# Weighted values of a small linear attention summed by TensorE on their way through the transposes

### What does this kernel compute?

```python
k = (src @ Wk_w.T + Wk_b).reshape(S, B, n, -1)
v = (src @ Wv_w.T + Wv_b).reshape(S, B, n, -1)
q = (inp @ Wq_w.T + Wq_b).reshape(S, B, n, -1)
k = unitnorm(k); q = unitnorm(q)
w = jax.nn.sigmoid(src @ Ww_w.T + Ww_b)
A = jnp.einsum('sbnq,sbnv->bnvq', k, v * w[:, :, :, None])
r = jax.nn.sigmoid(inp @ Wr_w.T + Wr_b)
out = jnp.einsum('sbnq,bnvq->sbnv', q, A) * r[:, :, :, None]
out = out.reshape(S, B, d) @ Wo_w.T + Wo_b
```

### Which lines change?

Sums of squares: ScalarE squares Q and K of eight tiles (a group) as soon as the group's bias adds are done, and VectorE sums the squares of a head between the bias adds of the next group. The sigmoid moves ahead of the root.

Factors: the inverse norm is now one reciprocal, refined in two fused steps; it is multiplied by r for Q and by w for K, so Q is scaled once by both, and K and V are left as they are. The factor of K (with w) is multiplied into the scores.

Weighted values: VectorE makes one product of 4096 elements for the four K, sums it, multiplies by the factor and weights V itself into one of two buffers. TensorE sums the four sequences while it turns them: a matmul with the identity for each of the four, adding into the same columns of PSUM. ScalarE also does the last step, scale and bias in one (`bg` is gate times output bias). GpSimd has no part.

```diff
                 for s in range(BATCH):
-                    pe.wait_ge(s_o, s + 1)
+                    pe.wait_ge(s_sv, s + 1)
...
                         for i in range(4):
-                            j = 4 * half + i
-                            mm = pe.transpose(t.PS[:, 4 + half, i * P:(i + 1) * P],
-                                              o[:, s % 2, j * P:(j + 1) * P], t.ident[:])
+                            for other in range(BATCH):
+                                mm = pe.matmul(t.PS[:, 4 + half, i * P:(i + 1) * P],
+                                               sv[:, s % 2, other * TILES + 4 * half + i, :], t.ident[:],
+                                               start=(other == 0), stop=(other == BATCH - 1))
...
             @block.scalar
-                act.wait_ge(s_v, 1)
-                act.activation(nrm[:], n2[:], ACT.Sqrt).then_inc(s_act, 1)
-                act.activation(qkv[:, :, W:COLS], qkv[:, :, W:COLS], ACT.Sigmoid).then_inc(s_act, 1)
-                for c in range(NCH):
-                    act.wait_ge(s_tr, c + 1)
-                    act.activation(ot[:, c * CH:(c + 1) * CH], t.PS[:, 4 + c % 2, :], ACT.Copy).then_inc(s_ot, 1)
+                for g in range(4):
+                    act.wait_ge(s_qkv, (g + 1) * GROUP)
+                    if g >= 2:
+                        act.wait_ge(s_n2, g - 1)
+                    act.activation(sq[:, g % 2], qkv[:, g * GROUP:(g + 1) * GROUP, Q:V], ACT.Square).then_inc(s_sq, 1)
+                act.activation(qkv[:, :, W:COLS], qkv[:, :, W:COLS], ACT.Sigmoid).then_inc(s_g, 1)
+                act.wait_ge(s_n2, 4)
+                act.activation(nrm[:], n2[:], ACT.Sqrt).then_inc(s_sd, 1)
+                for s in range(BATCH):
...
+                        act.activation(ot[:, c * CH:(c + 1) * CH], t.PS[:, 4 + half, :], ACT.Copy).then_inc(s_ot, 1)
...
+                        act.wait_ge(s_y, c + 1)
+                        act.activation(t.YT[:, c * CH:(c + 1) * CH], t.PS[:, 6 + half, :], ACT.Identity,
+                                       bias=bg[:, s:s + 1], scale=t.MOD[:, 3, GATE_A, s:s + 1]).then_inc(s_yt, 1)
...
             @block.vector
+                def norms(g):
+                    dve.wait_ge(s_sq, g + 1)
+                    dve.tensor_reduce(n2[:, g * GROUP:(g + 1) * GROUP], by_head(sq[:, g % 2]), AX, ALU.add).then_inc(s_n2, 1)
...
+                done(dve.tensor_tensor(bg[:], t.MOD[:, 3, GATE_A, :], bo[:, 0:1].broadcast_to((P, BATCH)), ALU.mult))
                 for i in range(NT):
                     dve.wait_ge(s_p, i + 1)
                     dve.tensor_tensor(qkv[:, i], t.PS[:, i % 4, 0:COLS], bias[:], ALU.add).then_inc(s_qkv, 1)
+                    if i % GROUP == 3 and i > GROUP:
+                        norms(i // GROUP - 1)
+                norms(3)
+                dve.wait_ge(s_n2, 4)
+                dve.wait_ge(s_sd, 1)
                 done(dve.tensor_scalar(nrm[:], nrm[:], 1e-18, None, ALU.max))
                 done(dve.reciprocal(rec[:], nrm[:]))
+                done(dve.tensor_tensor(nrm[:], rec[:], n2[:], ALU.mult))
+                done(dve.scalar_tensor_tensor(nrm[:], nrm[:], -0.5, rec[:], ALU.mult, ALU.mult))
+                done(dve.scalar_tensor_tensor(rec[:], nrm[:], 1.5, rec[:], ALU.add, ALU.mult))
+                done(dve.tensor_scalar(rec[:], rec[:], 1e12, None, ALU.min))
+                dve.wait_ge(s_g, 1)
+                dve.tensor_tensor(rec[:, :, HEADS:], rec[:, :, HEADS:], qkv[:, :, W:R], ALU.mult)
+                done(dve.tensor_tensor(rec[:, :, 0:HEADS], rec[:, :, 0:HEADS], qkv[:, :, R:COLS], ALU.mult))
+                done(dve.tensor_tensor(by_head(qkv[:, :, Q:K]), by_head(qkv[:, :, Q:K]),
+                                       rec[:, :, 0:HEADS].unsqueeze(3).broadcast_to((P, NT, HEADS, HD)), ALU.mult))
+
+                for s in range(BATCH):
+                    q = qkv[:, s * TILES:(s + 1) * TILES, Q:K].unsqueeze(1).broadcast_to((P, BATCH, TILES, P))
+                    done(dve.tensor_tensor(prod[:].rearrange("p (s i) f -> p s i f", s=BATCH), q,
+                                           qkv[:, :, K:V].rearrange("p (s i) f -> p s i f", s=BATCH), ALU.mult))
+                    done(dve.tensor_reduce(score[:], by_head(prod[:]), AX, ALU.add))
+                    done(dve.tensor_tensor(score[:], score[:], rec[:, :, HEADS:], ALU.mult))
                     if s >= 2:
                         dve.wait_ge(s_tr, 2 * (s - 1))
+                    dve.tensor_tensor(by_head(sv[:, s % 2]), by_head(qkv[:, :, V:W]),
+                                      score[:].unsqueeze(3).broadcast_to((P, NT, HEADS, HD)), ALU.mult).then_inc(s_sv, 1)
+                    dve.wait_ge(s_sv, s + 1)
...
-            @block.gpsimd
-            def _(pool):
-
-                FIRST, EACH = 9, 3
-                for s in range(BATCH):
-                    pool.wait_ge(s_s, s + 3)
-                    pool.wait_ge(s_v, FIRST + 2 + EACH * s)
-                    pool.tensor_tensor(sv[:].rearrange("p s (h e) -> p (s h) e", e=HD),
-                                       qkv[:, :, V:W].rearrange("p i (h e) -> p i h e", e=HD),
-                                       bcast(score[:], HD), ALU.mult).then_inc(s_sv, 1)
```

More of the change, by code:

```diff
@@ L1483, in attention3 @@
     COLS = 3 * P + 2 * HEADS
+    GROUP = NT // 4
     s_in, s_p, s_qkv = sem("a3_loaded"), sem("a3_projected"), sem("a3_biased")
[L1485 to L1487 removed]
+    s_sq, s_n2, s_sd, s_g = sem("a3_squared"), sem("a3_norms_summed"), sem("a3_norms_rooted"), sem("a3_gates")
+    s_v, s_sv = sem("a3_vector_steps"), sem("a3_weighted_values")
+    s_tr, s_ot, s_y, s_yt = sem("a3_turned"), sem("a3_turned_copied"), sem("a3_output"), sem("a3_gated")
     with ExitStack() as ctx:
@@ L1491, in attention3 @@
         w, bias = sb("w", [P, COLS]), sb("bias", [P, COLS])
-        wo, bo = sb("wo", [P, P]), sb("bo", [P, 1])
+        wo, bo, bg = sb("wo", [P, P]), sb("bo", [P, 1]), sb("bg", [P, BATCH])
         qkv = sb("qkv", [P, NT, COLS])
[L1494 to L1497, removed]
+        sq = sb("sq", [P, 2, GROUP, 2 * P])
+        prod, sv = sb("prod", [P, NT, P]), sb("sv", [P, 2, NT, P])
+        score = sb("score", [P, NT, HEADS])
         n2, nrm, rec = (sb(n, [P, NT, 2 * HEADS]) for n in ("n2", "nrm", "rec"))
@@ L1505, in load, with by_head @@
             sp.dma_start(bo[:], d["L3_bo"]).then_inc(s_in, 16)
+        def by_head(ap):
+            return ap.rearrange("p i (h e) -> p i h e", e=HD)
         norm_transpose(nc, t, sem, "a3", 3, SHIFT_A, SCALE_A, load)
@@ L1537, in _ @@
             def _(act):
-                act.wait_ge(s_v, 1)
-                act.activation(nrm[:], n2[:], ACT.Sqrt).then_inc(s_act, 1)
-                act.activation(qkv[:, :, W:COLS], qkv[:, :, W:COLS], ACT.Sigmoid).then_inc(s_act, 1)
-                for c in range(NCH):
-                    act.wait_ge(s_tr, c + 1)
-                    act.activation(ot[:, c * CH:(c + 1) * CH], t.PS[:, 4 + c % 2, :], ACT.Copy).then_inc(s_ot, 1)
+                for g in range(4):
[7 more added lines that the diff above has]
+                for s in range(BATCH):
+                    for half in range(2):
+                        c = 2 * s + half
+                        act.wait_ge(s_tr, c + 1)
+                        act.activation(ot[:, c * CH:(c + 1) * CH], t.PS[:, 4 + half, :], ACT.Copy).then_inc(s_ot, 1)
+                    for half in range(2):
+                        c = 2 * s + half
+                        act.wait_ge(s_y, c + 1)
+                        act.activation(t.YT[:, c * CH:(c + 1) * CH], t.PS[:, 6 + half, :], ACT.Identity,
+                                       bias=bg[:, s:s + 1], scale=t.MOD[:, 3, GATE_A, s:s + 1]).then_inc(s_yt, 1)
             @block.vector
@@ L1562, in _ @@
                     dve.tensor_tensor(qkv[:, i], t.PS[:, i % 4, 0:COLS], bias[:], ALU.add).then_inc(s_qkv, 1)
[L1563 to L1573, removed]
@@ L1574, in _ @@
-                done(last)
-                dve.wait_ge(s_act, 2)
+                    if i % GROUP == 3 and i > GROUP:
[3 more added lines that the diff above has]
+                dve.wait_ge(s_sd, 1)
                 done(dve.tensor_scalar(nrm[:], nrm[:], 1e-18, None, ALU.max))
                 done(dve.reciprocal(rec[:], nrm[:]))
-                done(dve.tensor_tensor(rec[:], rec[:], n2[:], ALU.mult))
-                done(dve.tensor_tensor(nrm[:], nrm[:], rec[:], ALU.add))
@@ L1581, in _ @@
[L1581 to L1586, removed]
```

8 lines of the change are left out of this document (removed).

### What did one profiled run look like?

How to read it: one execution, slowest core, us unless ns; L and a number is a source line. 1 busy time by engine, 2 the same in 40 slices (tenths; PEclk the granted TensorE clock), 3 DMA queues, 4 the chain that set the end, 5 groups by cost and what they waited for, 6 DMA issues and landing times. The chain is left out here.

```text
span 4894.8 us, 67703 instructions
## 1 busy us (share of the span) xinstructions
PE 4164.5 (85%) x21727; PEld 2199.2 (45%) x21763; DVE 3141.2 (64%) x6705; ACT 2386.8 (49%) x4327; POOL 797.9 (16%) x809
## 2 busy tenths in 40 slices
PE   6999999999999999789499996994999975996037
PEld 4555555555555555434244443332343434443026
DVE  5666566656665666544688884756778868126944
ACT  3555555555555555434166673532666741442013
POOL 0000000000000000023222211322222110330224
PEclk9999999999999999899699997995889977997558
DMA  1000000000000000000132210002221200000023
GB/s 43 5 5 5 5 5 5 6 5 5 5 6 5 5 5 6 9 11 6 39 63 52 49 29 13 7 7 48 53 47 30 54 13 1 11 6 5 0 80 89
DMA packets 70705, 103.60 MB, mean 21 GB/s; under 512 B 16112, under 2 KB 53872, under 8 KB 65616
## 3 DMA queue, kind: packets, MB, share of 16 engines
q1 hardware_dynamic: 68032, 96.22, 8.8%
q0 software_dynamic: 2496, 5.18, 0.3%
HBM read 75.21 MB, written 27.16 MB: 21 GB/s over the span
## 5 line engine op out<-in xcount | busy, mean ns | idle before, releaser
L2004 ACT ACTIVATE a_p<-PS 128x512 f32<-128x512 f32 (+3 forms) x1536 | 671.7, 492 | 344.1 <-PE PS L1895 335.1
L2341 ACT ACTIVATE a_p<-PS,a_nmax 128x1024 f32<-128x1024 f32 x520 | 580.7, 1117 | 478.7 <-DVE a_nmax L2398 465.6
L2398 DVE TENSOR_REDUCE a_nmax<-PS 128x1 f32<-128x1024 f32 x520 | 637.0, 1225 | 253.8 <-PE PS L2255 251.2
L2078 DVE TENSOR_REDUCE a_nmax<-PS 128x2 f32<-128x1024 f32 (+3 forms) x640 | 572.6, 904 | 166.2 <-PE PS L1905 161.7
L2281 PEld LDWEIGHTS PS<-ident,a_p 128*128 128x128 f32 x4096 | 451.5, 141 | 312.4 <-issue 241.3
L2281 PE MATMUL PS<-ident,a_p 128*128 128x128 f32 x4096 | 550.6, 277 | 12.5 <-issue 11.8
L2268 PE MATMUL PS<-a_blk,a_vst 128*64 128x512 f32 x2048 | 545.3, 616 | 0.0
L2438 DVE COPY a_blk<-PS 128x512 f32<-128x512 f32 x512 | 352.2, 688 | 188.5 <-PE PS L2281 186.4
L1895 PE MATMUL PS<-a_qs,a_ks 64*128 64x512 f32 (+3 forms) x1536 | 416.5, 458 | 46.2 <-ACT a_p L2004 43.6
L2228 POOL TENSOR_TENSOR a_diag<-ident,a_rec 128x1024 f32<-128x1024 f32 x64 | 121.5, 1898 | 1816.0 <-DVE a_rec L2405 1816.0
L1932 PE MATMUL PS<-a_p,a_vst 128*32 128x256 f32 (+2 forms) x4608 | 394.3, 416 | 16.4 <-ACT a_at L2012 15.3
(11 more groups left out here) (359 smaller groups left out, 5766.6 us busy)
## 6 DMA issues: line engine op xcount, KB each, us to landing
a_qs<-a_split SPq DMA_DIRECT2D x128, 128.0 KB
a_ks<-a_split SPq DMA_DIRECT2D x128, 128.0 KB
a_wqk<-in_L_qk SPq DMA_DIRECT2D x33, 256.0 KB, 2.7
a_split<-a_high SPq DMA_DIRECT2D x32, 256.0 KB, 4.3
a_split<-a_low SPq DMA_DIRECT2D x32, 256.0 KB, 4.9
f_w<-in_L_w SPq DMA_DIRECT2D x32, 128.0 KB, 2.1
a_qs<-a_nmaxt SPq DMA_DIRECT2D x256, 4.0 KB
f_sel_f<-in_gate_rows SPq DMA_DIRECT2D x3, 1024.0 KB, 4.8
```

The lines of the kernel that those rows point to most:

```text
L2004: act.activation(probs[:, x % RING, j, 0:WIDTH[s]], filled(("T", it, s, j))[:, 0:WIDTH[s]], ACT.Exp, scale=scale).then_inc(s_tf, 1)
L2078: last = dve.tensor_reduce(nm[:, it % 2, place, 2 * p:2 * p + 2, i % 4], ps[:, :, 0:rest], AX, ALU.max, negate=True)
L2341: act.activation(probs[c][:, j, i, :], score_ps[n % 2], ACT.Exp, bias=nmax[:, NS * c + n:NS * c + n + 1], accum_out=sums[:, c, n:n + 1]).t ...
L2398: dve.tensor_reduce(nmax[:, NS * c + n:NS * c + n + 1], score_ps[n % 2], AX, ALU.max, negate=True).then_inc(s_mx, 1)
```

### How long did it take before?

| | us |
|---|---|
| median of three runs | 4901.8 (4894.93 to 4905.52) |
| the profiled execution | 4896.5 |
| its span, first to last instruction | 4894.8 |
| VectorE busy in the span | 3141.2 (64%) |
| TensorE (matmul) busy in the span | 4164.5 (85%) |
| mean granted TensorE clock | 0.907 |

### Did it help?

The kernel now needs 1.4% less time.

The changed kernel took 4832.4 us (median of four runs, 4823.9 to 4844.1) against 4903.1 before; the ratio is 0.986, with a 95% interval of 0.983 to 0.989. The forecast was 4840, in a range of 4828 to 4858. The profiled execution took 4839.6 us (span 4837.6).

| step of the path | before | forecast | after |
|---|---|---|---|
| first projection pass to last bias add | 24.8 | 24.8 + 3.0 | 27.7 |
| last bias add to the chain of factors | 21.0 | 6.75 | 6.79 |
| chain of factors | 30.3 | 17.6 | 17.6 |
| loop over sequences, to the last weighting or gate | 98.4 | 56.4 | 56.4 |
| tail, to the last gated store | 6.5 | 12.2 | 11.7 |

A forecast was written before the change was run, and what follows sets the result against it. VectorE's order, partly held by GpSimd, was taken to bound the stage. New path 3.0 + 6.75 + 17.6 + 56.4 + 12.2 = 96.0 against 156.3 us, 60.3 less, giving 4840 us; range 4828 to 4858.

The forecast's parts named there:

- What bounds the stage: Whole stage: VectorE's written-out order sets the 156.3 us path from last bias add to last gated store, GpSimd's weighting included.
- the first product stands still until GpSimd is done: Old loop: VectorE's four products take 11.77 us instead of 4.63 because the first waits for GpSimd's weighting.
- Bias loop, 3.0 us: Bias adds: three interleaved sums of squares add 3.0 us, two at 0.7 to 0.8 and the last at 1.5.
- The last group, 6.75 us: Last bias add to the chain of factors: square 1.9, two table loads with sigmoid and root 4.7, hand-overs 0.15.
- The drain: Table switches: the skill page's drain of about 1380 ns each would add 2.8 us; the forecast took 1.30 us loads without it.
- Factors, 17.6 us: Chain of factors of a head: one reciprocal, fused steps at 1.26 us each, scaling of Q alone; 17.6 against 30.3 us.
- Loop, 56.4 us: Loop over sequences: product, reduce, factor and weighting on VectorE, 14.1 us each, 56.4 for four against 98.4 before.
- TensorE's sums and the tail, 12.2 us: Behind the last weighting: burst of 64 passes 9.3 us, outputs, hand-over and gated store, 12.2 against 6.5 us before.
- The low clock throughout: Rival, loop: TensorE stays at the low clock through the sums and becomes the bound; 16.5 us more, 4856; chance 0.13.
- the bare weight loads: Rival, TensorE's sums: weight loads don't hide, 0.42 or 0.63 us a pass, total time 4909 or 4963 us; chance 0.03.
- something else than GpSimd held the product: Rival, loop: the long first product stays, losing up to 21 us of the gain, 4861; chance 0.05.
- The next sublayer's first table load: Behind the stage: this load goes as the root's table is already in; it lies beside VectorE's sums and gives nothing.

The follow-up runs named there:

- e1: Kernel before the change, with VectorE weighting V itself and GpSimd doing nothing; stage 173.8 us against 181.1 before.
- e6: Changed kernel with the sums of squares moved from between the bias adds to behind the last add; stage 123.1 us against 120.2.
- e3: Changed kernel with root and sigmoid in the old order, root directly behind the last sum of squares; stage 120.0 us, 0.25 less.
- e9: Changed kernel with ScalarE giving the inverse root, VectorE's floor and reciprocal removed; stage 112.9 us against 120.2.
- e4: Changed kernel with unread matmuls before each burst of sums, 36 before the first and 5 before each other; stage 118.6 us against 120.2.
- e2: Changed kernel with the sum over the four sequences back on VectorE, TensorE only turning the sums; stage 143.1 us against 120.2.
- e5: Changed kernel with every sum on TensorE made twice, 128 passes a sequence instead of 64; stage 134.4 us against 120.2.
- e8: Changed kernel with the root first and the last sequence's weighting in two halves; stage 116.9 us against 120.2.
- e10: Changed kernel with root first, last weighting in two halves and the inverse root on ScalarE; 4835.4 us, stage 108.0 us.

### Why was the prediction right, step by step?

**What bounds the stage.** Right. VectorE's written-out order was the path, and GpSimd's weighting was part of it (e1). The step "the first product stands still until GpSimd is done" is shown by taking GpSimd's work away.

**Bias loop, 3.0 us.** Measured 2.9 (27.73 against 24.83). That VectorE would become the bound there, with a small loss at each sum and the largest at the last, is what the timelines show: TensorE's two waits of 0.58 us and 1.4 us at the end make 2.6 of the 2.9, where the forecast had twice 0.7 to 0.8, and 1.5. e6 shows that the sums in the loop are not free.

**The last group, 6.75 us.** Measured 6.79. The square takes 1.91 as extrapolated, and each table load 1.30 to the start of its function, both in one stretch. The drain that the Trainium skill (ScalarE: Activation LUTs, What ACT_TABLE_LOAD costs) states, an estimated 2.8 us for two switches, is not there: sigmoid and root start 1.29 us after the start of their loads. e3 shows that the second load and the sigmoid were on the path: 1.33 us of it go when the root comes first.

**Factors, 17.6 us.** Measured 17.61. The fused steps take 1.22 and 1.23 us, the price of a plain product, which was taken near the upper end; e9 shows what the remaining reciprocal is worth, 7.3 with its floor.

**Loop, 56.4 us.** Measured 56.35. The repeated operands cost nothing, as read from L1583.

**TensorE's sums and the tail, 12.2 us.** Measured 11.73. The burst took 9.04 instead of 9.3 and the outputs 1.98 from start to end instead of 1.9. The size was right, and of the course of the clock one step was not: the forecast let each burst start at the low clock and rise after 4 to 5 us, with 19 passes at the low level. Only the first does start there; the later ones start at 1.00, fall behind their first passes and stay low for some 3.4 us, about 16 passes. That the low stretch comes from the rest between bursts is shown by e4; that it hides beside VectorE, by e2 and e5.

**The rivals.** The low clock throughout (e4, e5) and the bare weight loads (e5) did not happen, and that something else than GpSimd held the product is ruled out by e1.

**Smaller terms.** The next sublayer's first table load went, as forecast, and gave nothing that shows: what lies behind the stage takes 213.1 to 214.6 us without it and 213.4 to 214.7 with it. Two parts of the change were not tried alone, the squares and the gated store on ScalarE; what they are worth is read from the rows. Three slips in the working moved neither the forecast nor a verdict: 2048 elements at 0.83 ns are 1.7 us and not 1.6, 23 and 3.0 us are 26 and not 27 for the bias adds, and 5 and 5 us below 4840 is 4830 and not 4828.

**What was mis-sized** is the scatter. The forecast gave the runs 5 us, from the three runs shown. The changed kernel's nine runs lie between 4823.9 and 4854.3, and two of them fall below the range's lower end of 4828. The median of the first four was 7.6 us under the forecast and that of the next five 2.7 over it, while the stage came out within 0.6 us. That the first median fell into the range owes something to luck; that the stage came out as forecast owes little to it. In the twelve traces the attentions ahead scatter by 14 us (layer 1) and 25 us (layer 2), and TensorE's granted clock goes with it; what moves the clock there was not tried.

### What carries over to other kernels?

Where a second engine works beside the bound one, look at what the bound engine's next instruction costs while it does: four weightings of 8.2 us on GpSimd cost VectorE more than doing them itself in 4.4 each (e1). A sum of a few terms before a transpose is nearly free on TensorE as long as its bursts stay below the pace of the engine that feeds them; only the last burst shows (5.3 us of tail here against four reduces of 7.08), and there the clock after a rest is in the price. And an order of table functions should put the one that is waited for first: the rest can hide.

### What had not been expected

The length of a burst of identical passes goes with the rest ahead of it. In the seven traces with bursts of 64 passes and rests between them, the bursts behind the first took 7.41 us after rests of 0.15 to 2.33 us (four times, in e3, e8, e9 and e10) and 8.79 to 10.28 us after rests of 2.43 to 4.88 us (seventeen times). Among the latter the longer rest does not mean the longer burst: 10.28 us after 3.42 and 9.86 after 4.88, both in e3. The changed kernel's rests, 2.43 to 3.25 us in its two traces, all lie on the slow side. The projections at the start of the stage vary with the clock too, 24.20 to 25.56 us where no sums lie between the adds. In a stage of 120 us such a difference is up to 1.5 us either way, as much as e4's edit brought.

A burst that followed its forerunner after 1.3 us (e8) or 0.15 us (e10) kept the full clock throughout, so splitting the last weighting gave twice: 2 us by the earlier start, and 1.6 by the clock.
